# Rounding in front of the down product: one VectorE operation for each 512 columns in place of two ScalarE passes

## The diff under test

The two ScalarE passes of `round_hid` and the semaphore between them go. VectorE does both, add and subtract, in one `tensor_scalar` that reads `hs` in f32 and writes `hq` in f16. In ScalarE's list the four calls of `round_hid` are taken out; in VectorE's list they stand after `shift`, after the sixth `conv`, after `ternary_weights` (which runs for the first pair only; so otherwise after `variances2`), and after `maxima_x`.

```diff
-            def round_hid(g, c):
-                wait(act, hs_ok, 4 * g + c + 1)
-                part = hs_f[:, c * 512:(c + 1) * 512]
-                nc.scalar.activation(part, part, ACT.Copy, bias=ROUND).then_inc(rnd_ok, 1)
-                if c == 0:
-                    wait(act, y_ps, g)
-                wait(act, rnd_ok, 4 * g + c + 1)
-                nc.scalar.activation(hq_f[:, c * 512:(c + 1) * 512], part, ACT.Copy, bias=-ROUND
-                                     ).then_inc(hq_ok, 1)
...
@@ ScalarE, step(a, b, c, d)
                 on(silu, c, 0)
                 on(squares0, a, 1)
-                on(round_hid, d, 0)
                 on(taps, c, 4)
-                on(round_hid, d, 1)
                 on(weight_sums, first(a))
                 on(taps, c, 5)
                 on(normalise, a)
                 on(silu, c, 1)
                 on(taps, c, 6)
                 on(take_xt, a)
-                on(round_hid, d, 2)
                 on(taps, c, 7)
                 on(split_parity, a)
-                on(round_hid, d, 3)
...
+            def round_hid(g, c):
+                wait(dve, hs_ok, 4 * g + c + 1)
+                if c == 0:
+                    wait(dve, y_ps, g)
+                nc.vector.tensor_scalar(hq_f[:, c * 512:(c + 1) * 512], hs_f[:, c * 512:(c + 1) * 512],
+                                        ROUND, ROUND, ALU.add, ALU.subtract).then_inc(hq_ok, 1)
...
@@ VectorE, step(a, b, c, d)
                 on(shift, a)
+                on(round_hid, d, 0)
                 on(conv, c, 4)
                 on(scale_out, b, 0)
                 on(scale_out, b, 1)
                 on(conv, c, 5)
+                on(round_hid, d, 1)
                 on(moments2, b, 0)
                 on(moments2, b, 1)
                 on(variances2, b)
                 on(ternary_weights, first(a))
+                on(round_hid, d, 2)
                 on(hid_max, c, 0)
                 on(conv, c, 6)
                 on(normalise2, b)
                 on(maxima_x, b)
+                on(round_hid, d, 3)
```

More of the change, by code:

```diff
@@ L192, in lm_tower_kernel @@
             "h1_ok", "bn1_ok", "mv1_ok", "rstd1_ok"))
-        shift1_ok, rnd_ok = sem("shift1_ok"), sem("rnd_ok")
+        shift1_ok = sem("shift1_ok")
         var0_ok, var1_ok, var2_ok = sem("var0_ok"), sem("var1_ok"), sem("var2_ok")
```

## What the kernel has to compute

```python
def act_quant(x):
    scale = 127.0 / jnp.clip(jnp.max(jnp.abs(x), axis=-1, keepdims=True), 1e-05)
    return jnp.clip(jnp.round(x * scale), -128, 127) / scale

def bit_linear(x, w):
    xq = x + jax.lax.stop_gradient(act_quant(x) - x)
    wq = w + jax.lax.stop_gradient(weight_quant(w) - w)
    return jnp.einsum('bsd,hd->bsh', xq, wq)

h = bit_linear(x, w1)                 # 256 -> 1024
h = depthwise_conv1d(h.transpose(0, 2, 1), conv_w, conv_b).transpose(0, 2, 1)
h = jax.nn.silu(h)
return bit_linear(h, w2)              # 1024 -> 256
```

## Where the time went without the edit

| | before |
|---|---|
| time, median of 2 runs | 330.71 us |
| the profiled execution's own time | 327.58 us |
| its span in the profile | 325.8 us |
| mean granted TensorE clock | 0.816 |
| TensorE (PE) busy | 235.0 us, 72% |
| VectorE (DVE) busy | 232.0 us, 71% |
| ScalarE (ACT) busy | 178.6 us, 55% |
| GpSimd (POOL) busy | 125.6 us, 39% |
| share of the chain that ended last | PE 36%, DVE 33%, issue 12%, POOL 6%, ACT 5%, DMA 4% |
| rounding, first ScalarE pass (L509) | 32 of 629 ns, 20.1 us |
| rounding, second ScalarE pass (L513) | 32 of 630 ns, 20.2 us |
| `hs` on GpSimd (L377) | 32 of 1268 ns, 40.1 us |

### Its profile

One profiled execution on the slowest core, in us unless ns is written; L12 is line 12 of the kernel. 1 busy time (PEld: TensorE's weight loads), 2 busy tenths in 40 slices (PEclk: granted clock), 3 DMA queues, 4 the chain that ended last, 5 costly groups with the idle time before them and its releaser, 6 DMA issues.

```text
span 325.8 us, 4775 instructions
## 1 busy us (share of the span) xinstructions
PE 235.0 (72%) x1538; PEld 170.8 (52%) x1538; DVE 232.0 (71%) x635; ACT 178.6 (55%) x368; POOL 125.6 (39%) x154
## 2 busy tenths in 40 slices
PE   2547597799499668976798679875997599364514
PEld 0206466567386557665566456754675377242302
DVE  0976746858985898499848994799669965962611
ACT  2054114667537862788258835785378447548551
POOL 5020113045135712582166315650557054609260
PEclk9955897999859995999589967996699759757567
DMA  6381200110020003000300030002100210010000
GB/s 183 73 290 27 54 21 0 49 26 1 14 60 1 2 21 84 3 0 8 93 7 2 1 90 18 0 2 73 32 2 0 65 34 0 1 34 0 1 32 32
DMA packets 16745, 11.72 MB, mean 36 GB/s; under 512 B 2831, under 2 KB 15952, under 8 KB 16720
## 3 DMA queue, kind: packets, MB, share of 16 engines
q1 hardware_dynamic: 15248, 10.64, 11.7%
q10 hardware_dynamic: 1472, 0.77, 0.9%
HBM read 4.07 MB, written 2.10 MB: 19 GB/s over the span
## 4 chain that ended last, share of the span: by engine, by line
PE 36%; DVE 33%; issue 12%; POOL 6%; ACT 5%; DMA 4%; SPq 2%; POOLq 0%; DVEq 0%; ACTq 0%
PE PS L638 9%; DVE mx L994 7%; PE PH L695 6%; PE PO L669 4%; PE PA L589 4%; PE PO L652 4%; DVE xq L973 3%; POOL h L363 3%; DVE hid L984 3%; DMA w_s<-in_w2T_dram 2%; DVE xn L953 2%; DVE amax L958 2%; PE PY L709 2%; POOL hid L385 2%; DVE ST L928 1%
## 5 line engine op out<-in xcount | busy, mean ns | idle before, releaser
L493 ACT ACTIVATE hid<-PH,cb_s,cw_x 128x256 f32<-128x256 f32 x64 | 35.8, 560 | 41.7 <-PE PH L695 41.6
L385 POOL TENSOR_TENSOR hid<-hid,tap 128x508 f32<-128x508 f32 x32 | 40.6, 1270 | 37.0 <-DVE hid L984 37.0
L695 PE MATMUL PH<-xsT,w1q 128*128 128x256 f16 x256 | 47.3, 333 | 8.5 <-DVE hid L984 8.1
L377 POOL TENSOR_TENSOR hs<-sl,rb 128x512 f32<-128x512 f32 x32 | 40.1, 1268 | 10.2 <-ACT rb L518 10.2
L928 DVE TENSOR_TENSOR ST<-PS,tri 128x512 f32<-128x512 f32 x32 | 22.0, 689 | 30.4 <-PE PO L669 24.8
L638 PE MATMUL PS<-QP,KM 128*128 128x256 f32 x128 | 41.5, 458 | 0.0
L984 DVE SCALAR_TENSOR_TENSOR hid<-PH,cw_x,hid 128x254 f32<-128x254 f32 x64 | 29.8, 474 | 15.4 <-ACT tap L496 15.3
L355 POOL TENSOR_TENSOR rrw<-rrq,vw_b 128x512 f32<-128x512 f32 x8 | 8.4, 1056 | 82.0 <-DVE rrq L896 82.0
L695 PEld LDWEIGHTS PH<-xsT,w1q 128*128 128x128 f16 x256 | 28.0, 119 | 19.3 <-DVE hid L984 11.4
L669 PEld LDWEIGHTS PO<-VD,ST 128*64 128x64 f32 x512 | 30.4, 138 | 7.3 <-issue 6.1
L669 PE MATMUL PO<-VD,ST 128*64 128x32 f32 x512 | 33.0, 222 | 0.4 <-DVE ST L928 0.4
(11 more groups left out here) (140 smaller groups left out, 449.1 us busy)
## 6 DMA issues: line engine op xcount, KB each, us to landing
QP<-QT SPq DMA_DIRECT2D x32, 64.0 KB, 2.0
VD<-Vn SPq DMA_DIRECT2D x32, 64.0 KB, 2.1
out_dram<-y SPq DMA_DIRECT2D x8, 256.0 KB, 2.2
w_s<-in_w1T_dram SPq DMA_DIRECT2D x1, 1024.0 KB, 5.5
w_s<-in_w2T_dram SPq DMA_DIRECT2D x1, 1024.0 KB, 7.9
fusw_s<-in_fusw_dram ACTq DMA_DIRECT2D x1, 512.0 KB, 4.3
feat_p<-feat SPq DMA_DIRECT2D x7, 64.0 KB, 2.0
ids_b<-in_ids_dram SPq DMA_DIRECT2D x4, 64.0 KB, 4.1
```

The costliest lines, as they stand in the source:

```text
L377: nc.gpsimd.tensor_tensor(hs[:, 2 * c:2 * c + 2, :, :].rearrange("p j u t -> p j (u t)"), sl[:, 2 * c:2 * c + 2, :, :].rearrange("p j u t ...
L385: nc.gpsimd.tensor_tensor(part, part, tap[:, c % 2, :, :, 0:T - 1], ALU.add).then_inc(tap0_ok, 1)
L493: nc.scalar.activation(hid[:, j, :, :].rearrange("p u t -> p (u t)"), hidps(j), ACT.Identity, bias=cb_s[:, j:j + 1], scale=cw_x[:, j, 1:2])
L695: ins = nc.tensor.matmul(hidps(j), w1q[:, k, j * 128:(j + 1) * 128], xsT_v[:, h, :, k, :], start=(n == 0), stop=(n == 2 * KC - 1))
```

## Expected

The prediction took VectorE and TensorE, in turns, to bound the kernel: 330.7 us before, plus 17 for six passes, minus 6 for gaps and the last two passes, is 341.7, say 341 us, range 332 to 349.

## Timing with the edit

Run time went up by 2.0%.

| | before | after |
|---|---|---|
| time, median | 330.58 us (10 runs) | 336.86 us (11 runs) |
| ratio to before, 95% interval | | 1.020 (1.0156 to 1.0243) |
| the profiled execution's own time | 327.58 us | 335.64 us |
| its span | 325.8 us | 333.9 us |
| VectorE busy | 232.0 us | 249.1 us |

The change made the kernel about 2% slower, by 6.3 us between the medians. Some executions of every kernel are a few per cent longer at a lower granted clock; the ratios leave them out, the medians do not, so the two need not agree to the last digit. The two profiled executions are 8.1 us apart. 1.3 us of that lies ahead of the first maximum over silu's output (78.73 us before, 80.05 after), where no rounding has run yet; another execution of the changed kernel reached it at 86.26 us, so this part varies by itself.

A forecast was written before the change was run, and what follows sets the result against it.

The forecast's parts named there:

- the 17 us for six passes: VectorE's added time in the six passes with pairs b, c and d: about 2.8 us each, 17 us at most.
- the 6 us taken off: Two deductions: 3 us for gaps on VectorE and 3 us for the last two passes.
- VectorE and TensorE take turns on the path, and ScalarE is hardly on it: Full pass, some 34 us: VectorE alone carries 246.27 to 258.96 us; ScalarE's roundings are on the chain only in the last two.
- A rounding of 512 columns takes about 0.45 us, 1.8 us a pair: Each new VectorE operation, judged from tensor_scalars of 2048 and 2 columns: 0.45 us, 1.8 us a pair, 14.4 us in all.
- Rounds 1 and 2 each wait about 0.5 us for GpSimd: Roundings beside GpSimd's residual and last part of hs: about 0.5 us of waiting added for each, an estimate.
- About 2.8 us in each of the six passes: Operation lengths plus GpSimd waits on VectorE, in each of six passes with pairs b, c and d.
- Minus 3 us for gaps that soak up part of it: Gaps on VectorE absorb part of the added work: 3 us taken off.
- Minus 3 us for the last two passes: At the end, ScalarE's 0.64 us rounding passes, with taps queued behind, were on the chain: 3 us taken off.
- The way to the other side: Roundings fall into VectorE's waits, and ScalarE's 40 us relief brings taps and down products earlier: about 328 us; no separate chance.

## Looking back

### Why the prediction was right, and where it was too high

The prediction said 341 us, slower, with 332 to 349 as its range; measured were 336.9 us, 1.020 times the time before (1.0156 to 1.0243). It was slower, as forecast, and for the reason forecast, more work in the part of a pass that VectorE carries alone; whether by more or less than 2% the interval leaves open. The sum was 4 us too high, and that it was no further off is partly luck: the 17 us for six passes should have been about 7.6, the 6 us taken off about 1, and the two errors go against each other.

The main cause is that the four roundings of a pair, called rounds 0 to 3 here, stand in the part of each pipeline pass that VectorE carries, from `shift`, the last step of the first layer norm, to the second maximum over silu's output. That part grew from 12.76 to 14.02 us in each full pass of the pipeline, and in the profiles the six passes from the first to the seventh first maximum grew from 199.2 to 206.4 us. A pause of the same length, put there in the kernel before with the roundings left on ScalarE, made it take 1.0175 times as long (1.0102 to 1.0248), and the change measured beside it 1.0150 times (1.0099 to 1.0202). With the same VectorE roundings at other places, two of them in a gap in which VectorE waits for TensorE, the ratio was 1.0068 (1.0021 to 1.0114).

**VectorE and TensorE take turns on the path, and ScalarE is hardly on it.** Right. With ScalarE's passes kept beside VectorE's roundings, the full passes took the same time to 0.03 us; the relief of ScalarE was worth 1.9 us, all of it behind them.

**A rounding of 512 columns takes about 0.45 us, 1.8 us a pair.** Right for the operation: 0.41 to 0.45 us where nothing held it, worked out from one of 2048 columns. What it adds between its neighbours' starts is 0.33 us.

**Rounds 1 and 2 each wait about 0.5 us for GpSimd.** Right for round 2: 0.92 us, and 0.66 us when it was cut to 2 columns, against 0.20 without GpSimd at work. The prediction took this from a 2-column shift that ended together with a GpSimd operation. The Trainium skill says it in "SBUF — State Buffer", section "Who interferes with whom": a `tensor_scalar` on VectorE can take a port pair that it shares with GpSimd; whoever issues first has it for its whole instruction, and the other is blocked. The trace agrees: round 2 began at 217.70 us beside a GpSimd multiplication that ran to 218.34, and took 0.92 us. Wrong for round 1: it ran 0.45 us, inside VectorE's wait for the residual, and cost the path only the 0.18 us by which the residual on GpSimd became longer.

**"About 2.8 us in each of the six passes".** (Four roundings of 0.45 us and two waits of 0.5.) This is the step that failed: the term was 1.26 us. By rows: 0.33 for round 0, 0.18 for round 1, 0.85 for round 2, and minus 0.09 behind it. Round 3 added 0.21 us there, but since everything behind round 2 had moved, the two normalisations `xn` no longer met GpSimd's tap addition and fell from 1.03 to 0.73 us. Contention that is added at one place took some away at another. With round 2 back on ScalarE the normalisations were at 0.98 to 1.05 us again.

**Minus 3 us for gaps that soak up part of it.** What was soaked up was not in gaps of VectorE but in TensorE's stretches, and its size differed between executions: in the first profile of the change the six passes grew by 7.2 us, where six times 1.26 is 7.6; in a second profile of the same kernel by 3.0 us. Once in each pass, after a part in which it had gaps (busy 5.13 of 8.65 us), TensorE falls to half speed, 1.2 GHz, and later comes back to 2.4 GHz: after 10.2 us in most passes, 6.8 or 13.7 in some, by the granted clock in slices of 0.5 us. The Trainium skill, "TensorE: Matmul & The Clock Gate", section "What's actually happening", says that the throttled clock is the default and activity releases it, with just these two levels; the traces agree on the levels, a granted clock of 0.50 or 1.00.

The length of TensorE's stretch follows from the moment at which full speed comes back. In 30 of 36 stretches of full passes, in nine profiles, the stretch was 15.09 us plus half the time from its start to that moment, within 0.03 us; the other six were 0.10 to 0.23 us longer. Before, full speed came back 11.9 to 12.5 us into the stretch, and the stretches took 21.03 to 21.33 us. With 0.72 us more in VectorE's part it came back at 11.1 to 11.3, the stretches took 20.66 to 20.72 us, and the ratio was 1.0003: the falls to half speed were 34.1 us apart in both kernels, so that a longer VectorE part let them come earlier in the stretch. With 1.26 us more they were 34.1, 37.5 and 34.1 us apart in the first profile; in one stretch half speed began with the stretch and lasted 13.7 us, and the four took 20.42, 21.93, 21.04 and 20.73 us; the ratio was 1.015 to 1.020 in two measurements. With up to 0.87 us more, the ratios were 0.9971 to 1.0079. So in these runs the first 0.7 us of VectorE time cost almost nothing, and 1.26 us cost most of its length (one for one would be 2.3%); the step from 0.87 us (1.0079, 1.0027 to 1.0132) to 1.26 us with the pauses (1.0175, 1.0102 to 1.0248) is about 1%, but these intervals overlap. What sets the moments at which the clock falls and rises was not tried, so this part is read from the profiles and not shown by a run.

**Minus 3 us for the last two passes.** Too much: 0.45 us in the profiles (from the seventh first maximum to the end, 47.88 us before and 47.43 after). ScalarE's relief is worth 1.9 us there: with its passes kept beside VectorE's roundings this part took 49.33 us. But VectorE's roundings meet GpSimd's four parts of hs back to back, and each had to wait for the end of one: one of 1.48 us and two of 1.38 in the last pass but one, and three of them 4.08 us on the chain of the last pass, before the down product could begin (the chain of waits after):

```profile
322.11 4.08 DVE hq L992 x3
326.19 0.11 issue
326.30 0.42 DVE hq L992
326.73 0.05 issue
326.77 3.61 PE PY L706 x16
```

**The way to the other side, that the roundings fall into VectorE's waits and the time comes to 328 us.** It did not happen where the change put them. Elsewhere it came closer: with the roundings at other places, two of them in a wait for TensorE, the ratio was 1.0068, and with round 2 alone back on ScalarE 1.0003, but neither was faster than before.

### What to carry to other kernels

That an operation takes a third of the time on another engine (0.41 us in place of 1.26 in two passes) is no gain when it moves from an engine off the path to the one on it; ask first which part of the pass each new place lies in, and put the work where that engine waits for another. A VectorE `tensor_scalar` from SBUF to SBUF next to a GpSimd operation can wait for most of it (here up to 1.48 us in place of 0.41, beside operations of 1.27), so read the other engine's timeline at the place. And where two engines take turns, do not count microseconds one for one: the other's clock can make a short delay good and not a longer one, as in the profiles here.

### What the runs showed of the hardware

- The same TensorE stretch of a full pass, about 120 matmul records, took 18.96 to 19.25, 20.42 to 20.74, 21.02 to 21.33 or 21.92 to 21.97 us, at mean granted clocks of 0.82, 0.75, 0.76 and 0.69. The half speed (1.2 GHz) in it lasted 6.8 us in the first group, 10.2 in the next two and 13.7 in the last. The values recur across kernels and chips; two profiles of the changed kernel had them in different order (20.42, 21.93, 21.04, 20.73 and 21.92, 21.03, 18.96, 21.28).
- VectorE's roundings and GpSimd's multiplications took turns when both had work without a break: three roundings beside four GpSimd multiplications of 1.27 us took 1.36 us each (4.08 us), and the four multiplications 5.28 us.
- A VectorE rounding of 0.45 us between two GpSimd additions lengthened the pair from 1.42 to 1.59 us; one of 2 columns at the same place did not (1.42).
- A maximum over 1024 columns on VectorE was hardly lengthened by GpSimd's work beside it (1.93 to 1.95 us with it in full passes, 1.91 without).
